# Two blocks' k products at the start, and the second block's token tiles asked for chunk by chunk

### Which function is being tuned?

```python
def ffn(x, W_r, W_k, W_v, mu_r, mu_k):          # x: 4096 x 1024 on one core
    x_prev = concatenate([zeros, x[:-1]])
    xr = mu_r * x + (1 - mu_r) * x_prev
    xk = mu_k * x + (1 - mu_k) * x_prev
    r = sigmoid(xr @ W_r.T)
    k = square(relu(xk @ W_k.T))
    return r * (k @ W_v.T)

x = x + 0.5 * ffn(layernorm(x), ...)
x = x + attention(layernorm(x), w_q, w_k, w_v, w_o)     # causal
x = x + 0.5 * ffn(layernorm(x), ...)
```

### What does the change do?

The first two blocks are written anew in one start sequence. TensorE does k of block 0, then k of block 1, then r and v of block 0, then r and v of block 1; from block 2 on the order is as before. Block 1 gets its own xnf and xk buffers, block 0 its own relu buffer. Tiles 4 to 7 are asked for when chunks 2, 3, 4 and 5 of wk have landed. TensorE turns tiles 4, 5 and 6 between the chunks of k of block 0, and VectorE takes their statistics between the pairs of chunks of xk. The lists of GpSimd, VectorE and ScalarE for blocks 0 and 1 are put in a new order. The plan of PSUM banks for these blocks changes with it (its lines are left out here, as are the lists of GpSimd and the guards of the key tiles).

```diff
     def sp_ffn1(e):
         for t in range(4):
             sp_x(e, t)
-        for k in range(8):
-            e.wait_ge(wk_ld[k], 16)
         for t in range(4, 8):
+            e.wait_ge(wk_ld[t - 2], 16)
             sp_x(e, t)
         for k in range(6):
             e.wait_ge(wv_ld[k], 16)
...
-    def pe_block0(e):
+    def pe_start(e):
         at_bank = {}
         for c in range(LEAD):
             e.wait_ge(wk_ld[c], 16)
             e.wait_ge(xk_done, c + 1)
-            for oc in range(8):
+            for oc in range(7):
                 if c == 0:
                     at_bank[oc] = wait_bank(e, ("k", 0, oc))
                 mm_k(e, 0, oc, c, at_bank[oc][0])
+            if c % 2 == 1:
+                pe_turn(e, 4 + c // 2)
...
+        pe_turn(e, 7)
+        b, f = wait_bank(e, ("k", 0, 7))
+        for c in range(8):
+            t = mm_k(e, 0, 7, c, b)
+        t.then_inc(f, 1)
+        for c in range(LEAD):
+            e.wait_ge(xk_done, 8 + c + 1)
+            for oc in range(8):
+                if c == 0:
+                    at_bank[oc] = wait_bank(e, ("k", 1, oc))
+                mm_k(e, 1, oc, c, at_bank[oc][0])
+        e.wait_ge(xk_done, 16)
+        for oc in range(8):
+            for c in range(LEAD, 8):
+                t = mm_k(e, 1, oc, c, at_bank[oc][0])
+            t.then_inc(at_bank[oc][1], 1)
         for c in range(8):
             e.wait_ge(wr_ld[c], 16)
-            e.wait_ge(xr_done, c + 1)
-            for m in range(2):
...
+        for m in range(4):
+            pe_r(e, 0, m)
+        e.wait_ge(sq_done, 8)
+        for c in range(8):
+            e.wait_ge(wv_ld[c], 16)
             for m in range(2):
...
+                    at_bank[m] = wait_bank(e, ("v", 0, m))
+                t = mm_v(e, 0, m, c, at_bank[m][0])
...
         for m in range(2, 4):
...
+            pe_v(e, 0, m)
...
     def pe_ffn(e, n):
-        for oc in range(8):
+        for oc in range(8 if n > 1 else 0):
             pe_k(e, n, oc)
...
+    def dve_start(e):
+        for t in range(4):
+            dve_stats1(e, t)
         for m in range(4):
             dve_turn(e, m)
...
         for j in range(4):
-            dve_diff(e, 0, 2 * j, 2 * j + 2)
-            e.wait_ge(d_done, j + 1)
-            dve_mix(e, 0, "xk", 2 * j, 2 * j + 2)
-        e.wait_ge(xk_done, 8)
+            dve_pairs(e, 0, j)
+            if j == 0:
+                dve_edge(e, 0)
+            dve_stats1(e, 4 + j)
+        dve_turn(e, 7)
...
+        for j in range(4):
+            dve_pairs(e, 1, j)
         dve_mix(e, 0, "xr", 0, 8)
-        dve_edge(e, 0)
+        e.wait_ge(xk_done, 16)
+        dve_mix(e, 1, "xr", 0, 8)
+        dve_edge(e, 1)
...
     def dve_ffn1(e):
-        for t in range(4):
-            dve_stats1(e, t)
-        dve_mix0(e)
-        for t in range(4, 8):
-            dve_stats1(e, t)
-        e.wait_ge(edge_done, 1)
-        for t in range(4, 8):
-            dve_turn(e, t)
-        dve_diff_all(e, 1)
-        dve_xk(e, 1, 0, 8)
-        dve_xr(e, 1, 0, 8)
-        dve_edge(e, 1)
+        dve_start(e)
+        dve_stats1(e, 8)
+        dve_stats1(e, 9)
         dve_gate(e, 0, 0)
+        dve_stats1(e, 10)
         dve_gate(e, 0, 1)
-        dve_stats1(e, 8)
+        dve_stats1(e, 11)
         dve_gate(e, 0, 2)
+        dve_stats2(e, 0)
         dve_gate(e, 0, 3)
-        for t in range(9, 12):
-            dve_stats1(e, t)
-        dve_stats2(e, 0)
         dve_stats2(e, 1)
-        for n in range(1, NB):
-            if n > 1:
-                dve_gate(e, n - 1, 3)
+        dve_diff_all(e, 2)
+        dve_xk(e, 2, 0, 8)
+        dve_gate(e, 1, 0)
+        dve_stats2(e, 2)
+        dve_gate(e, 1, 1)
+        dve_stats2(e, 3)
+        dve_stats1(e, 12)
+        dve_stats1(e, 13)
+        dve_xr(e, 2, 0, 8)
+        dve_edge(e, 2)
+        dve_stats2(e, 4)
+        dve_stats1(e, 14)
+        dve_gate(e, 1, 2)
...
```

More of the change, by code:

```diff
@@ L102, in fill_plan @@
     late = [4, 5, 6, 7, 0, 1, 2, 3]
-    for m in range(4):
-        put(("T", m), m)
+    for m, b in enumerate((6, 7, 2, 3)):
+        put(("T", m), b)
+    for oc, b in enumerate((0, 1, 4, 5, 6, 7, 2)):
+        put(("k", 0, oc), b)
+    for m in range(4, 7):
+        put(("T", m), 3)
+    put(("T", 7), 0)
+    put(("k", 0, 7), 3)
+    for oc, b in enumerate((4, 5, 6, 7, 2, 1, 0, 3)):
+        put(("k", 1, oc), b)
     for n in range(2 * NB):
@@ L134, in fill_plan @@
             continue
-        for oc in range(8):
-            put(("k", n, oc), (6, 7, 0, 1, 2, 3, 4, 5)[oc] if n == 1 else late[oc])
+        if n >= 2:
+            for oc in range(8):
+                put(("k", n, oc), late[oc])
         if n == 0:
[L138 to L143, removed]
+            for what in "rv":
+                for m in range(4):
+                    put((what, n, m), (4, 6, 0, 2)[m], 2)
         else:
@@ L219, in build_program @@
     }
-    r_first = [at(f"r0_{k}", 1024, F32, aK + 32768 + 4096 * k) for k in range(2)]
+    r_first = [at(f"r0_{k}", 1024, F32, aK + 40960 + 4096 * k) for k in range(2)]
+    xk_second = at("xk1_1", 4096, BF16, aK + 8192)
+    relu_first = at("relu0", 4096, BF16, aK + 16384)
+    xnf_second = at("xnf1_1", 8 * W, BF16, aK + 24576)
     x_home = {8: 0, 9: 1, 0: 2, 1: 3, 4: 4, 5: 5, 6: 6, 7: 7, 2: 8, 3: 9}
@@ L256, in n2_buf, with xnf_buf, xk_buf, relu_buf @@
         return xn2_last[t - NT + 4] if t >= NT - 4 else xn2[t % 2]
+    def xnf_buf(n):
+        return xnf_second if n == 1 else ff(n)["xnf"]
+    def xk_buf(n):
+        return xk_second if n == 1 else ff(n)["xk"]
+    def relu_buf(n):
+        return relu_first if n == 0 else ff(n)["relu"]
     def r_buf(n, m):
@@ L354, in sp_keys @@
         e.wait_ge(nrm_done[1], t + 1)
-        if t // 4 == 4:
+        if t // 4 == 1:
+            wait_full(e, ("k", 1, 7))
+        elif t // 4 == 2:
+            wait_full(e, ("v", 0, 3))
+        elif t // 4 in (3, 4):
+            e.wait_ge(edge_done, 2)
+        elif t // 4 == 5:
             for m in (2, 3):
@@ L531, in pool_ffn1 @@
             pool_rstd1(e, t)
-            for k in ((), (0, 1), (), (2, 3, 4, 5, 6, 7))[t]:
+            for k in ((0,), (1,), (), (2, 3, 4, 5, 6, 7))[t]:
                 pool_weights(e, "wk", F1["wk"], k, wk_ld[k])
@@ L535, in pool_ffn1 @@
             pool_weights(e, "wr", F1["wr"], k, wr_ld[k])
-        for k in range(8):
-            pool_weights(e, "wv", F1["wv"], k, wv_ld[k])
         for t in range(4, 8):
             pool_rstd1(e, t)
-        pool_add(e, 0, 0)
+            for k in (2 * t - 8, 2 * t - 7):
+                pool_weights(e, "wv", F1["wv"], k, wv_ld[k])
         pool_rstd1(e, 8)
         pool_rstd1(e, 9)
+        pool_add(e, 0, 0)
+        pool_rstd1(e, 10)
         pool_add(e, 0, 1)
-        pool_rstd1(e, 10)
         pool_rstd1(e, 11)
         pool_add(e, 0, 2)
-        for n in range(1, NB):
+        pool_rstd(e, 1, 0)
+        pool_add(e, 0, 3)
+        pool_rstd(e, 1, 1)
+        pool_add(e, 1, 0)
+        pool_rstd(e, 1, 2)
+        pool_add(e, 1, 1)
+        pool_rstd(e, 1, 3)
+        pool_rstd1(e, 12)
+        pool_rstd1(e, 13)
+        pool_rstd(e, 1, 4)
+        pool_rstd1(e, 14)
+        pool_add(e, 1, 2)
+        pool_rstd(e, 1, 5)
+        pool_rstd1(e, 15)
+        for n in range(2, NB):
             pool_add(e, n - 1, 3)
-            if n == 1:
-                pool_rstd(e, 1, 0)
-                pool_rstd(e, 1, 1)
             pool_rstd(e, 1, 4 * n - 2)
@@ L615, in mm_k @@
         F = ff(n)
-        return e.matmul(bank(b), c3(F["wk"], 1024)[:, c, 128 * oc:128 * oc + 128], c3(F["xk"])[:, c, :],
+        return e.matmul(bank(b), c3(F["wk"], 1024)[:, c, 128 * oc:128 * oc + 128], c3(xk_buf(n))[:, c, :],
                         start=(c == 0), stop=(c == 7))
@@ L628, in mm_v @@
         for h in range(2):
-            t = e.matmul(bank(b + h), c3(F["relu"])[:, c, 128 * m:128 * m + 128],
+            t = e.matmul(bank(b + h), c3(relu_buf(n))[:, c, 128 * m:128 * m + 128],
                          c3(F["wv"], 1024)[:, c, 512 * h:512 * h + 512], start=(c == 0), stop=(c == 7))
         return t
-    def pe_block0(e):
+    def pe_start(e):
         at_bank = {}
@@ L649, in pe_block0 @@
             t.then_inc(at_bank[oc][1], 1)
+        pe_turn(e, 7)
[10 more added lines that the diff above has]
+        e.wait_ge(xk_done, 16)
+        for oc in range(8):
+            for c in range(LEAD, 8):
+                t = mm_k(e, 1, oc, c, at_bank[oc][0])
+            t.then_inc(at_bank[oc][1], 1)
         for c in range(8):
             e.wait_ge(wr_ld[c], 16)
-            e.wait_ge(xr_done, c + 1)
+        for m in range(4):
+            pe_r(e, 0, m)
+        e.wait_ge(sq_done, 8)
+        for c in range(8):
+            e.wait_ge(wv_ld[c], 16)
             for m in range(2):
                 if c == 0:
-                    at_bank[m] = wait_bank(e, ("r", 0, m))
-                t = mm_r(e, 0, m, c, at_bank[m][0])
+                    at_bank[m] = wait_bank(e, ("v", 0, m))
```

(129 more changed lines are left out.)

### What does the profiler show before the change?

One profiled execution on the slowest core, in us unless ns is written; L12 is line 12 of the kernel. 1 busy time (PEld: TensorE's weight loads), 2 busy tenths in 40 slices (PEclk: granted clock), 3 DMA queues, 4 the chain that ended last, 5 costly groups with the idle time before them and its releaser, 6 DMA issues.

```text
span 1472.7 us, 20478 instructions; the slowest of 8 cores (1465.2 to 1472.7 us)
## 1 busy us (share of the span) xinstructions
PE 1419.1 (96%) x6656; PEld 648.9 (44%) x6656; DVE 687.3 (47%) x1287; ACT 524.1 (36%) x852; POOL 370.5 (25%) x450
## 2 busy tenths in 40 slices
PE   5898999999999999999999999999999699999998
PEld 2333444444444444444444444444444244444443
DVE  6568888872300013433524434354456365444442
ACT  2454555454222324232322233332334333333322
POOL 4055554444400000001101101012223233333331
PEclk9899999999999999999999999999999899999999
DMA  8966665636750001443444525555589553454422
GB/s 143 203 138 144 155 164 142 159 87 133 159 95 0 1 0 26 96 125 84 90 94 94 127 66 126 107 127 131 118 171 239 122 149 125 130 144 144 144 98 75
DMA packets 205512, 172.12 MB, mean 117 GB/s; under 512 B 170448, under 2 KB 170448, under 8 KB 205408
## 3 DMA queue, kind: packets, MB, share of 16 engines
q1 hardware_dynamic: 179632, 92.05, 28.1%
q0 software_dynamic: 25312, 78.66, 20.4%
q10 hardware_dynamic: 464, 0.11, 0.0%
HBM read 92.38 MB, written 58.75 MB: 103 GB/s over the span
## 4 chain that ended last, share of the span: by engine, by line
PE 89%; DMA 5%; DVE 3%; POOL 2%; issue 1%; ACT 1%; SPq 0%; DVEq 0%; POOLq 0%; ACTq 0%
PE ps L778 15%; PE ps L797 15%; PE ps L629 15%; PE ps L622 13%; PE ps L616 12%; PE ps L766 8%; PE ps L754 8%; PE ps L741 4%; DMA wr<-wr 2%; DMA S_n<-xn 2%; DMA xs<-x 1%; DVE bn L838 1%; POOL xs L508 0%; DVE xk L866 0%; ACT xn L1077 0%
## 5 line engine op out<-in xcount | busy, mean ns | idle before, releaser
L629 PE MATMUL ps<-wv,relu 128*128 128x512 bf16 x1008 | 227.5, 385 | 18.4 <-issue 13.6
L622 PE MATMUL ps<-wr,xr 128*128 128x512 bf16 x1024 | 233.1, 386 | 10.0 <-DMA wr<-wr 5.5
L778 PE MATMUL ps<-K,Q 128*128 128x512 bf16 (+3 forms) x1152 | 233.1, 361 | 0.9 <-ACT Q L1195 0.9
L797 PE MATMUL ps<-V,pT 128*128 128x512 bf16 x1056 | 233.1, 379 | 0.0
L616 PE MATMUL ps<-xk,wk 128*128 128x512 bf16 x1024 | 226.8, 382 | 4.8 <-DVE xk L866 2.8
L1170 ACT ACTIVATE pc<-ps,nmax 128x512 bf16<-128x512 f32 (+1 forms) x144 | 93.6, 651 | 273.5 <-DVE nmax L989 187.8
L778 PEld LDWEIGHTS ps<-K,Q 128*128 128x128 bf16 x1152 | 110.5, 98 | 123.3 <-issue 1.4
L629 PEld LDWEIGHTS ps<-wv,relu 128*128 128x128 bf16 x1008 | 99.7, 99 | 141.6 <-issue 26.1
L622 PEld LDWEIGHTS ps<-wr,xr 128*128 128x128 bf16 x1024 | 100.8, 99 | 136.1 <-issue 20.0
L616 PEld LDWEIGHTS ps<-xk,wk 128*128 128x128 bf16 x1024 | 100.6, 98 | 127.9 <-issue 9.2
L922 DVE SCALAR_TENSOR_TENSOR r<-ps,r 128x1024 f32<-128x1024 f32 x63 | 76.5, 1221 | 172.2 <-PE ps L629 171.9
(11 more groups left out here) (62 smaller groups left out, 1128.7 us busy)
## 6 DMA issues: line engine op xcount, KB each, us to landing
x<-S_x SPq DMA_DIRECT2D x64, 512.0 KB, 3.9
xs<-x SPq DMA_DIRECT2D x32, 512.0 KB, 5.3
S_x<-xs POOLq DMA_DIRECT2D x32, 512.0 KB, 3.6
S_x<-x POOLq DMA_DIRECT2D x32, 512.0 KB, 4.4
out<-x POOLq DMA_DIRECT2D x30, 512.0 KB, 4.0
S_n<-xn POOLq DMA_DIRECT2D x32, 256.0 KB, 5.8
wk<-wk POOLq DMA_DIRECT2D x16, 256.0 KB, 5.8
wr<-wr POOLq DMA_DIRECT2D x16, 256.0 KB, 10.1
```

The source lines that it names most:

```text
L622: t = e.matmul(bank(b + h), c3(F["xr"][n % 2])[:, c, 128 * m:128 * m + 128], c3(F["wr"], 1024)[:, c, 512 * h:512 * h + 512], start=(c == 0 ...
L629: t = e.matmul(bank(b + h), c3(F["relu"])[:, c, 128 * m:128 * m + 128], c3(F["wv"], 1024)[:, c, 512 * h:512 * h + 512], start=(c == 0), st ...
L778: t = e.matmul(bank(p)[:, 0:w], q3[:, k, 128 * (i % 4):128 * (i % 4) + 128], K[:, c, k, 0:w], start=(k == 0), stop=(k == 7 and c < len(wid ...
L797: t = e.matmul(bank(p + h), c3(pT[g % RING], 128)[:, j, :], V[:, 4 * c + j, 512 * h:512 * h + 512], start=(a == 0 and j == 0), stop=(a == ...
```

### How fast was the old version?

| | |
|---|---|
| time, median of 3 runs (lowest to highest) | 1475.05 us (1474.59 to 1475.51) |
| time of the profiled execution | 1474.22 us |
| its span, slowest core (all eight) | 1472.7 us (1465.2 to 1472.7) |
| TensorE busy | 1419.1 us, 96% of the span |
| VectorE busy | 687.3 us, 47% |
| ScalarE busy | 524.1 us, 36% |
| GpSimd busy | 370.5 us, 25% |
| granted TensorE clock, mean of the slowest core | 0.987 |

### Faster or slower?

Change in run time: +0.30%.

The changed kernel takes 1480.03 us, the kernel before 1475.58 us beside it; the ratio is 1.0030, with a 95% interval of 1.0017 to 1.0042. It is slower by 0.3%. (Executions in which cores of one die ran at a lowered clock count in the medians but in none of the ratios, and the profiled execution of the fifth experiment had two such cores, so its means in the table of the experiments are over the other six.)

What follows compares the result with a forecast made beforehand. Up to 134 us TensorE is held by arrivals and list order, not its own work. Block 1 ending near 120 against 133.8 us gains 14, less some 2, so about 12 stays: 1463 us, range 1456 to 1472.

Steps and rivals of the forecast that it cites:

- Some 2 us I give back for a late gate ... and for a low clock: Blocks 0 and 1: some 2 us lost to a gate behind statistics of tiles 12 to 14 and low clock after starved k.
- The slower way that it named: Tile 4 lands at 42 us, gates (1,2), (1,3) queue 8 us: about 1479 us; slower by over 0.2% given 0.09.
- Arrival of tiles 4 to 7: Start: tiles asked for some 8 us earlier, sharing full DMA engines; tile 4 at 32 us, tile 7 at 42 us.
- k of block 0 as the price: k of block 0 waits for turns of tiles 4 to 6, ending near 49 us instead of 38.
- The comparison of 133.8 us: Block 2 starts at 133.8 us before; block 1's r and v now end near 120 us, a gain of 14 us.
- the 120 forecast: r and v of block 1 end near 120 us, against block 2's start at 133.8 us before.
- Everything after block 2 only moves forward: After block 2: later work only moves forward, so about 12 us of the gain stays.

Runs made afterwards that it cites:

- the fifth experiment: Changed kernel with all four r sigmoids of block 1 forward in ScalarE's list and gates (1,2), (1,3) forward in VectorE's: 1475.29 us, ratio 1.0018 to the kernel before.
- run 12: Not a follow-up run: words of "block 0's gates run 12 us later"; the first gate runs at 74.4 us before, 86.4 to 87.5 in the new order.

### Why was the prediction wrong?

It forecast 1463 us, 12 us faster; the kernel became slower, by a ratio of 1.0030 (1.0017 to 1.0042).

**Main cause.** In the changed kernel two sigmoids of r of block 1, which free PSUM banks for the next r products, stand in ScalarE's list behind normalizations of key tiles that aren't ready. On every core TensorE waits 8.6 us for them, and in the 6 us behind the longer wait the granted clock is 0.50 to 0.56 on six cores, close to the lower level of 1.2 GHz, and 0.76 to 0.78 on two. With these two sigmoids moved forward and nothing else changed, the kernel took 1475.18 us, ratio 1.0005 to the kernel before (0.9983 to 1.0026), and k of block 3 started at 172.3 us in the mean instead of 176.6 (before: 172.6). That takes most of the loss away: of these 4.3 us, 3.4 come from the list and 0.9 from a tile 4 that came earlier; more it can't give, as TensorE then waits 7.7 us for the next sigmoid, in k of block 2. The intervals of the two kernels overlap slightly, so the times alone don't show it. The milestones do: counted from the turn of tile 4 (its transposition by TensorE, on which the start hangs), k of block 3 began after 139.4 to 140.4 us on the eight cores of the changed kernel, and after 135.6 to 137.2 with the two sigmoids moved.

**The step that failed first: "Some 2 us I give back for a late gate ... and for a low clock".** It makes the forecast gain a loss. From k of block 1 to the end of block 1 lie five products of 13.8 us, 69 us. They took 80.6 us on the slowest core (50.75 to 131.34 us): 8.6 us of waiting and 2.9 us mostly of half clock. The forecast priced a gate behind the statistics of tiles 12 to 14; what came late was ahead of that, in ScalarE's list, which the prediction had not followed. The slower way that it named, a gate queue of 8 us, gave 1479 us, close to what was measured, but the tile was not late and the queue was another.

**Arrival of tiles 4 to 7: right.** Tile 4 was put at 32 us and tile 7 at 42; their statistics began at 28.1 to 34.0 and 40.2 to 46.1 us. The early asks seem even to pay by themselves: in the old order they moved k of block 3 from 172.6 to 170.3 us, in one profiled execution of each kernel.

**k of block 0 as the price: right in kind, some 3 us short.** It was to stop for the turns of tiles 4 to 6 and to end near 49 us, k of block 1 near 64. On core 6, where tile 4 was turned at 34.74 us, k of block 1 ended at 64.6 us. Over eight cores that turn came at 33.5 to 39.4 us, and k of block 1 began at 53.2 us in the mean. What follows is a chain of fixed length: when the tiles were asked for as before, k of block 2 came 8.1 us later, but again 96.8 us after the turn.

**The comparison of 133.8 us: the latest core.** The forecast set its 120 us for the end of block 1 against 133.8. k of block 2 began at 128.0 to 133.7 us on the eight cores before, 131.2 in the mean. Measured against that, the same sum offers 11 us, not 14.

**The second step that failed: "Everything after block 2 only moves forward".** It costs the gain even where the sigmoids don't wait. With all four sigmoids of block 1 moved forward, k of block 2 did start at 121.8 us, near the 120 forecast and 9 us ahead of the kernel before; the kernel still took 1474.51 us, ratio 1.0015 (0.9999 to 1.0031). Of those 9 us 0.7 were left when k of block 3 began, at 171.9 us against 172.6 before. TensorE then waited 5.0 us for VectorE's gate; with two gates forward as well, 7.7 us for relus (time 1475.29 us, ratio 1.0018); with those forward too, 8.5 us for the next gate (1477.44 us, 1.0025). k of block 3 began at 171.9 to 174.1 us in all of them. The work of the other engines for block 3 starts no earlier: VectorE's difference of block 3 began at 147.1 to 153.1 us in the mean, 148.4 before. In the new order block 0's gates run 12 us later; the statistics of key tiles 2 and 3 stand behind the mixing of block 2, and the asks for tiles 14 and 15 wait for these key tiles and come some 17 to 21 us later; and where VectorE's gates were moved forward, GpSimd's adds behind them were not, so that VectorE waited 3.4 us for one. These links are read from the timelines, none was varied by itself, and whether a full rewrite of the lists would turn the head start into time stays open.

TensorE's half clock and ScalarE's strict order, both taken from the traces above, are also what the Trainium skill states, in "TensorE: Matmul & The Clock Gate". Its section "Wait — 56ns, not 53.3ns?" gives a 512-column matmul 426.7 ns from start to start at 1.2 GHz and 215.7 ns at 2.4; the trace agrees, with weight loads 0.42 to 0.43 us apart behind the wait, at 118.80 and 119.22 us, and 13.81 us for 64 matmuls elsewhere. Its section "Architectural detail: the array is 16× 32×32, not 1× 128×128" says that ScalarE and VectorE take their instructions strictly first in, first out; here a sigmoid whose product was complete at 99.3 us ran at 117.3, behind a normalization that ScalarE stood idle for.

### What carries over to other kernels?

When products change places, follow each PSUM bank to the instruction that frees it, and that instruction back through its engine's list: whatever stands ahead of it and waits for something else is now on TensorE's path. A product brought forward pushes another back; ask what that one sets off (here gates, adds and normalizations, and behind them the asks for later tiles) and when it is next needed. Where an instruction moves forward in one engine's list, look at what follows it in another's: here the adds behind two gates kept their place. And compare milestones over all cores: the slowest one may be slowest for a reason far from the change.

### What did the runs show of the hardware?

The wait behind the attention differs from core to core more than the change is worth. Ahead of the first v product of the second FFN TensorE waited 6.3 to 15.6 us before and 7.4 to 23.0 us after. On core 6 after, ScalarE held relus behind one normalization, for which it waited 23.2 us until a store of an earlier tile had landed; the one large transposing load beside it took 33.1 us to land, and 26.6 us on core 2 before. The mean over eight cores hardly moved, 11.1 to 11.8 us; in three of the eight profiled executions, that of the changed kernel among them, the slowest core, which sets the time, was the one with the longest wait there. Why the store lands so late was not tried.

The half clock behind a wait, in the changed kernel on core 6 (by stretch; the granted clock is the third number from the end):

```profile
106.00:118.40 12.40, 3.78 (x17) 1.51 (x17) 6.89 (x12) 4.08 (x4) 3.80 (x4) 0.94 0.57 177
118.40:124.40 6.00, 5.76 (x15) 2.17 (x17) 5.49 (x11) 0.00 (x0) 3.84 (x5) 0.56 0.32 80
124.40:131.30 6.90, 6.90 (x33) 3.11 (x32) 6.59 (x13) 4.52 (x4) 2.52 (x4) 1.00 0.75 216
```

After 6.7 us without a matmul the clock was at its lower level, 1.2 GHz, for most of the next 6 us: a product of 16 matmuls that takes 3.5 us at 2.4 GHz (a quarter of 13.8) took 6.0.
